# Biased attention: key and query loads divided into three pieces, and maxima that run 8 units ahead of the scores in place of 16

## What was changed

`AHEAD` goes from 16 to 8. Each load of keys, formerly 38 and 16 rows for each half of the partitions, becomes loads of 32, 16 and 6 rows; each load of queries, formerly 22 and 32 rows, becomes loads of 32, 16 and 6 rows. What lands where is the same, and the counts that the consumers wait for follow the number of loads.

```diff
-AHEAD = 16
+AHEAD = 8
...
-        LK, LQ, LR = 4 * 16, 4 * 16, 2 * 16
+        LK, LQ, LR = 6 * 16, 6 * 16, 2 * 16
...
                         src = k_laid[g * HG + h:(g + 1) * HG:2, :, n].rearrange("a r n -> r a n")
                         at = h * HALF
-                        sp.dma_start(keys[i][at:at + LAID, :, n].bitcast(F32), src).then_inc(k_loaded[i][b], 16)
-                        sp.dma_start(keys[i][at + LAID:at + KROWS, :, n].bitcast(F32),
-                                     src[AUX:AUX + HD0]).then_inc(k_loaded[i][b], 16)
+                        for to, rows in ((AUX, slice(AUX, LAID)), (LAID, slice(AUX, AUX + HD0)), (0, slice(0, AUX))):
+                            sp.dma_start(keys[i][at + to:at + to + rows.stop - rows.start, :, n].bitcast(F32),
+                                         src[rows]).then_inc(k_loaded[i][b], 16)
...
                         src = q_laid[g * HG + h:(g + 1) * HG:2, :, n].rearrange("a r n -> r a n")
                         at = h * HALF
-                        sp.dma_start(quer[g][at:at + AUX + HD0, :, :].bitcast(F32),
-                                     src[0:AUX + HD0]).then_inc(q_loaded[g], 16)
-                        sp.dma_start(quer[g][at + AUX + HD0:at + KROWS, :, :].bitcast(F32),
-                                     src[AUX:LAID]).then_inc(q_loaded[g], 16)
+                        for to, rows in ((AUX + HD0, slice(AUX, LAID)), (AUX, slice(AUX, AUX + HD0)), (0, slice(0, AUX))):
+                            sp.dma_start(quer[g][at + to:at + to + rows.stop - rows.start, :, :].bitcast(F32),
+                                         src[rows]).then_inc(q_loaded[g], 16)
```

## The computation

```python
score = jnp.einsum('bhsd,bhnd->bhsn', q, k) / scale + bias[None]
attn = jax.nn.softmax(score, axis=-1)
out = jnp.einsum('bhsn,bhnd->bhsd', attn, v)
```

## Where the time went without the edit

| what | value |
|---|---|
| device time, median of 3 runs | 5289.2 us (5280.6 to 5293.48) |
| span of the profiled execution (its own device time is not listed apart) | 5273.1 us |
| busy share of the span | PE 90%, DVE 79%, ACT 58%, POOL 21% |
| maxima: DVE TENSOR_REDUCE, line 956, 2048 of them | 2474.7 us, 1223 ns each |
| exponentials: ACT ACTIVATE, line 821, 4096 of them | 2230.6 us, 595 ns each |
| maxima's matmuls, line 1007, 4096 of them | 1474.0 us, 461 ns each |
| scores' matmuls, line 1023, 4096 of them | 1513.3 us, 448 ns each |
| key loads, lines 692 and 693 | 256 of 304 KB and 256 of 128 KB |

### Profiler output for the unedited kernel

How to read it: one execution, slowest core, us unless ns; L and a number is a source line. 1 busy time by engine, 2 the same in 40 slices (tenths; PEclk the granted TensorE clock), 3 DMA queues, 4 the chain that set the end, 5 groups by cost and what they waited for, 6 DMA issues and landing times. The chain is left out here.

```text
span 5273.1 us, 101047 instructions
## 1 busy us (share of the span) xinstructions
PE 4750.9 (90%) x39176; PEld 2433.6 (46%) x39176; DVE 4145.9 (79%) x5059; ACT 3061.5 (58%) x5260; POOL 1117.5 (21%) x1152
## 2 busy tenths in 40 slices
PE   5579999999999999999999988558999969999998
PEld 3223333333333333333333356435666646666666
DVE  4489999999999999999999233377765447877877
ACT  1138888888888888888888712112222225555554
POOL 0000011202112021121211220254420004344443
PEclk8669999999999999999999999879999979999999
DMA  5434422322222222222221127632210030110100
GB/s 181 132 98 138 138 87 88 97 76 82 85 72 81 74 84 77 70 85 72 85 75 55 36 83 237 206 94 74 61 50 9 3 130 24 30 29 25 30 27 18
DMA packets 236953, 421.64 MB, mean 80 GB/s; under 512 B 36745, under 2 KB 141210, under 8 KB 236432
## 3 DMA queue, kind: packets, MB, share of 16 engines
q1 hardware_dynamic: 189680, 341.85, 21.0%
q0 software_dynamic: 30048, 66.76, 4.1%
q10 hardware_dynamic: 16896, 8.39, 0.7%
HBM read 324.51 MB, written 129.17 MB: 86 GB/s over the span
## 5 line engine op out<-in xcount | busy, mean ns | idle before, releaser
L956 DVE TENSOR_REDUCE attn_mpart<-attn_ps_max 128x2 f32<-128x1024 f32 x2048 | 2474.7, 1223 | 94.8 <-PE attn_ps_max L1007 85.1
L821 ACT ACTIVATE attn_probs<-attn_ps_exp 128x512 f32<-128x512 f32 x4096 | 2230.6, 595 | 411.0 <-PE attn_ps_exp L1023 331.3
L1007 PE MATMUL attn_ps_max<-attn_keys,attn_quer 54*128 54x512 f32 x4096 | 1474.0, 461 | 104.5 <-DVE attn_mpart L956 62.4
L1023 PE MATMUL attn_ps_exp<-attn_quer,attn_keys 54*128 54x512 f32 x4096 | 1513.3, 448 | 21.8 <-DMA attn_quer<-m_rows 20.7
L1038 PE MATMUL attn_ps_out<-attn_probs,attn_vals 128*32 128x256 f32 x16384 | 1312.1, 392 | 9.8 <-ACT route_o L826 9.2
L1023 PEld LDWEIGHTS attn_ps_exp<-attn_quer,attn_keys 54*128 54x128 f32 x4096 | 620.0, 185 | 860.1 <-ACT attn_probs L821 769.3
L1038 PEld LDWEIGHTS attn_ps_out<-attn_probs,attn_vals 128*32 128x32 f32 x16384 | 323.6, 108 | 750.8 <-issue 416.4
L1007 PEld LDWEIGHTS attn_ps_max<-attn_keys,attn_quer 54*128 54x128 f32 x4096 | 589.5, 189 | 169.7 <-DVE attn_mpart L956 106.0
L577 POOL DMA_INDIRECT x_rows<-route_pay,route_now x256 | 252.3, 985 | 431.7 <-DMA x_rows<-route_pay,route_now 359.5
L1576 POOL DMA_INDIRECT ra_rows<-y_rows,slots x256 | 255.5, 998 | 316.2 <-DVE ra_total L1743 244.5
L1707 ACT ACTIVATE ra_row<-ra_psS 128x512 f32<-128x512 f32 x112 | 66.9, 597 | 369.9 <-PE ra_psS L1628 369.9
(11 more groups left out here) (367 smaller groups left out, 5394.2 us busy)
## 6 DMA issues: line engine op xcount, KB each, us to landing
attn_keys<-k_laid SPq DMA_DIRECT2D x256, 304.0 KB
attn_vals<-v_aug SPq DMA_DIRECT2D x128, 512.0 KB, 16.1
attn_keys<-k_laid SPq DMA_DIRECT2D x256, 128.0 KB
x_rows<-attn_zeros POOLq DMA_DIRECT2D x16, 1280.0 KB, 10.4
exp_x<-x_rows SPq DMA_DIRECT2D x64, 320.0 KB
exp_w1w<-in_w SPq DMA_DIRECT2D x64, 256.0 KB
y_rows<-exp_y SPq DMA_DIRECT2D x64, 256.0 KB
q_laid<-proj_parts SPq DMA_DIRECT2D x32, 256.0 KB
```

Source lines behind the costliest of these rows:

```text
L821: act.activation(probs[k % 2][:, j, :], ps_exp[bank_of(g, n)][:, :], ACT.Exp).then_inc(exp_done, 1)
L956: dve.tensor_reduce(mpart[i][:, kb, TC * pair + tile::TC * NPR], ps_max[buffer][:, :, :], AX, ALU.max).then_inc(unit_read, 1)
L1007: mm = pe.matmul(ps_max[buffer][:, h, :], quer[at % NG][half(h), pair, tile * P:(tile + 1) * P], keys[at % 2][half(h), pair, kb * CH:(kb + ...
L1023: pe.matmul(ps_exp[bank_of(g, n)][:, :], keys[g % 2][half(h), pair, k * P:(k + 1) * P], quer[g][half(h), pair, :], start=True, stop=True). ...
```

## Timing with the edit

The kernel now needs 0.78% less time.

The kernel takes 5238.65 us (median of 6 runs, 5227.3 to 5258.42) against 5283.73 us before (6 runs, 5276.71 to 5293.48). The ratio is 0.9922, with a 95% interval of 0.9905 to 0.994: faster by 45 us between the medians, with 32 to 50 us inside the interval. The profiled execution took 5241.25 us, its span is 5239.6 us.

The account below looks back on a forecast made before the run. The prediction took VectorE's maxima to bound the attention's steady part, and waits on loads its start. Gains of about 9, 9.1 and 19 us made 37 us, with about 1 us possibly lost to late rows: 5253 us, range 5243 to 5274.

Parts of the forecast that it names:

- First keys about 9 us earlier: Biased attention's start: first key loads arrive about 9 us sooner, estimated as half of 18 us from issue to use.
- 8 units fewer, 9.1 us: Attention's start: 8 fewer units of maxima before the first score, at 1.135 us each, save 9.1 us.
- The wait for the first rows gone, about 19 us: Attention's start: VectorE's 20.7 us idle, while first scores await their row maxima, vanishes or nearly so, saving about 19 us.
- The 8 units come back at no charge, and rows come late by 1 us in all: Later attention steps: the 8 units cost nothing; row maxima may be late beside the first four steps' clearing stores, 1 us total.
- The sum: Attention's start: earlier first keys, 8 fewer units and the vanished wait for first rows together save 37 us.
- The claim that nothing outside the attention's start would move: Whole kernel: the change acts in the biased attention, its price is at that stage's start; little comes from the steady part.
- My reading that the 38-row loads spread badly over the DMA engines: First key loads: about 50 GB/s on two of sixteen engines; pieces of 32, 16 and 6 rows should mostly use all.
- The strongest way to slower: Attention's 31 later steps: undivided chain delay makes rows 2 us late each, losing 62 us, about 5315 us; chance of slower 0.04.

## Afterwards

### Why the direction and the cause were right and the time fell outside the range

The prediction was 5253 us, range 5243 to 5274; the median came to 5238.65 us. The main cause of the gain is the division of the loads before the attention's first step. While whole key loads of 38 rows drain, about two of the sixteen DMA engines are busy (a share of 0.13). So the first loads kept SyncE's queue until 313 us. The first step's row maxima, which must go to DRAM and come back before its scores can start, were ready at 303 us, but their store was issued only at 316.6 us and had landed only at 337 us. With the loads divided and the maxima still 16 units ahead of the scores (a unit is one of VectorE's 2048 maxima), the idle time at the first scores fell from 20.7 to 0.3 us and the kernel took 5250.74 us, 33 us less than before. With the lead cut to 8 units and the loads whole it took 5282.82 us, no change. With the lead at 8 and only the loads before the first step divided it took 5248.89 us, 29 us less by the ratio.

Point by point, for the attention's start, from the traces before and after:

- "First keys about 9 us earlier": from the first transfer's issue to the first maximum 20.9 us became 13.2 us, so 7.7 us. About right.
- "8 units fewer, 9.1 us": 82.8 us from the first maximum to the first unit that goes with a score, against 91.9 us with the lead at 16 and the same loads, so 9.1 us. Right.
- "The wait for the first rows gone, about 19 us": 20.68 us became 0.21 us. Right.
- "The 8 units come back at no charge, and rows come late by 1 us in all": the first four steps take 79.5 to 85.3 us as before, and TensorE's weight loads show 1.2 us of waiting for rows in all of them. The 8 units now run in the last step but one, which took 80.0 us in place of 79.1, so they cost 0.9 us there. All later steps together gave back 1.5 us in one trace and about 6 us in the other. Right, or nearly so.

The sum was 37 us, and the attention as a whole is 36 us shorter in the first trace of the change and 33 us in the second. That sum was right. What failed is the base from which it was subtracted, the time outside the attention, which had no term, and the width of the range.

- The base. I subtracted from 5289.2 us, the median of three executions that lie 13 us apart; six gave 5283.7 us, and those timed beside the experiments have medians of 5284.2 and 5285.8 us. That is 5.5 us of the 14 us by which the prediction missed. The same sum from 5283.7 us gives about 5247 us, and the range moved with it would reach down to about 5237.5 us, below the measured time. As a ratio, 5253 / 5289.2 = 0.9932 lies inside the measured 0.9905 to 0.994.
- The claim that nothing outside the attention's start would move. The projection before it ended earlier in both traces of the change: the attention's first transfer was issued at 200.8 and 202.7 us, against 207.4 and 207.3 us in two of the kernel before. No term of mine held these 5 to 7 us. With the divided loads alone it was 207.5 us, with the smaller lead alone 209.1 us and with a lead of 8 and the loads divided before the first step only 203.6 us. With a lead of 8 and as many loads as in the change, but key pieces of 19 rows, it was 209.4 us. So whether the change or chance causes it stays open. It and the base together leave 2 to 4 us of the 14, which is less than the spread of single executions.
- The width. I left 10 us below the likeliest time, while single executions of the changed kernel differ by 31 us (5227 to 5258), and the stages behind the attention took 2276 us in one trace of the kernel before and 2293 us in another.

My reading that the 38-row loads spread badly over the DMA engines was tested apart. With three pieces of 19, 19 and 16 rows, as many as in the change, the kernel took 6447 us (one run), and from 230 to 260 us, among the first loads, 34 GB/s moved at a DMA share of 0.10; with 32, 16 and 6 rows it was 174 GB/s at 0.82. So it is the number of rows, not the number of pieces. The traces also have every packet of a transfer with its time. Counting packets of 1 KB or more, exactly two are under way for 0.68 of the time from 209 to 260 us in the kernel before, exactly one for 0.87 of the time from 230 to 260 us with 19 rows, and 16 or more for 0.80 of the time from 209 to 260 us after the change. In the 3 us from which the prediction read about 50 GB/s, 12 of the 35 such packets belong, by their size, to GpSimd's clearing stores, so that rate is not the key loads' alone; two were under way there for 0.96 of the time. The Trainium skill, "DMA: Bandwidth & Descriptors", section "Why a DMA increments its semaphore by 16 and not by 1", says that a transfer "picks the largest k ≤ 16 that divides both of those dim sizes" as its number of DMA engines; the two are the slowest dimension of the source and of the destination, here the rows. By that rule, as an estimate, 38 rows run on 2 engines, 19 on 1, and 32 or 16 on all 16. The traces agree: two packets under way, one, and 16 or more. For 22 rows the rule gives 11 engines, so calling the query loads of 22 rows badly spread as well was a guess; no run here measures them alone.

The strongest way to slower, rows that come too late for a lead of 8, did happen with the loads left whole, but in the first four steps only: TensorE waited 3.0 us for rows there, and these steps took 4.3 us longer than before. No rows came late in the later steps. The way of a store through a backlog was not a fixed length: in the fourth of these steps the store, issued later with the lead of 8, took 5.9 us where it had taken 12.6.

### What to carry to other kernels

Look at the share of busy DMA engines beside the GB/s: here a full queue at a share of 0.13 meant transfers that used few engines. Cutting their 38 rows into 32 and 6 more than doubled the rate of the first loads (82 to 173 GB/s from 209 to 260 us), where cutting them into 19 and 19 cost 1160 us. A shorter lead gained only once what it hid was short: the lead alone gained nothing, and after the loads were divided its 8 units paid their 9 us at the start. Take a prediction's base and the width of its range from the spread of single executions, not from the median of three.

### What the runs showed of the hardware that was not expected

The divided loads keep the DMA engines busy longer for the same bytes. The page's line of the main queue, before and after the change (packets, MB, share of 16 engines):

```profile
q1 hardware_dynamic: 189680, 341.85, 21.0%
...
q1 hardware_dynamic: 195504, 341.87, 29.8%
```

Seen over the span, that is 0.298 x 5239.6 = 1561 us of all sixteen engines against 0.210 x 5273.1 = 1107 us, 41% more, with 3% more packets. Both traces have 54320 packets of 4 KB; one takes 0.34 us on average after the change and 0.21 us before. Why is not shown. With the division before the first step only the share is 21.4%, so most of this falls inside the steps, where the transfers are not what the attention waits for.

Some of what later steps gave back goes with TensorE's clock. Windows of one step after the change, and last of the same place in the kernel before (stretch, length, busy PE, PEld, DVE, ACT, POOL, granted clock, DMA share, GB/s):

```profile
1066.00:1070.00 4.00, 4.00 (x44) 1.42 (x44) 3.94 (x6) 3.50 (x7) 0.00 (x0) 1.00 0.41 89
1070.00:1074.00 4.00, 2.86 (x32) 1.09 (x24) 3.96 (x3) 2.50 (x6) 0.00 (x0) 1.00 0.00 0
1074.00:1078.00 4.00, 4.00 (x32) 1.20 (x24) 3.90 (x10) 2.57 (x5) 0.00 (x0) 0.61 0.00 0
1078.00:1082.00 4.00, 4.00 (x28) 1.40 (x24) 3.76 (x10) 1.94 (x4) 0.00 (x0) 0.50 0.01 4
...
1116.00:1120.00 4.00, 2.86 (x28) 1.02 (x24) 3.93 (x4) 2.51 (x5) 0.00 (x0) 1.00 0.13 51
```

While VectorE was busy with maxima and the router's small operations, TensorE was busy for only 2.86 of 4 us, and then the granted clock went from full, 2.4 GHz, to half, 1.2 GHz. It was back at full by 1090 us. That step took 90.5 us; in the kernel before, its counterpart took 87.8 us at full clock throughout. But TensorE was busy for the same 2.86 of 4 us there, as the last line shows, and its clock did not fall, so this dip alone does not explain the fall. In the second trace of the kernel before, the clock did fall in this step, which took 88.0 us. Falls came in one and three of the 31 steps after the first in the two traces of the kernel before, and in four and seven in the two of the changed kernel, for the most part in different steps. Whether the change makes them more frequent is not settled.
